# The fifth block's taps issued singly behind the mixing, in the state-space slots of a five-stage network

### Which function is being tuned?

```python
zxbcdt = jnp.einsum('blc,pc->blp', h, wi)
z, xBC = zxbcdt[..., :512], zxbcdt[..., 512:1152]
dt = jax.nn.softplus(zxbcdt[..., -8:] + dtb)
xBC = causal depthwise convolution of xBC over time, 4 taps
xBC = jax.nn.silu(xBC + cb)
xs, Bm, Cm = xBC[..., :512], xBC[..., 512:576], xBC[..., 576:]
...
s = s * dA_t + (dt_t * x_t) * B_t      # scan over time, 8 heads
y = einsum(s, C_t) + d_skip * xs
y = y * silu(z)
y = y * rsqrt(mean(y * y) + EPS) * nw
h = einsum('bld,cd->blc', y, wo)
```

### What does the change do?

In slot 2, VectorE's three taps of the fifth block (index 4) are issued one by one: the first behind `weigh` (the mixing), the two others in slot 3 behind `decay_inter`. The activation of that block moves behind `finish` (sum and gating of y), and its tanh on ScalarE behind `copy_yT` and `scale_h` of the slot before. The operations and their sizes stay the same.

```diff
# ScalarE, in each slot
-                    if a.i == 3:
-                        tanh_chunk(ahead, 4)
                     if k > 0 or begun:
                         copy_yT(before)
                     if k > 0 and before.l == 0:
                         scale_h(before)
+                    if a.i == 3:
+                        tanh_chunk(ahead, 4)
# VectorE
+            def tap(a, o, k):
+                if k == 0:
+                    dve.wait_ge(S["chunk_in"], a.chunks(o))
+                    dve.wait_ge(S["halo_in"], a.steps())
+                    dve.sem_inc(passed["dve"], 1)
+                else:
+                    dve.wait_ge(S[f"conv{k}"], a.chunks(o))
+                m = (o - 1) % CHUNKS
+                nc.vector.scalar_tensor_tensor(out=block_of(a, o), in0=raw[:, o, :, k:k + P], scalar=cw[:, a.l, m, k:k + 1], in1=block_of(a, o),
+                                               op0=ALU.mult, op1=ALU.add).then_inc(S[f"conv{k + 1}"], 1)
+
             def convolve(a, o):
...
+                for k in range(TAPS - 1):
+                    tap(a, o, k)
# VectorE, in each slot
                     if a.i == 2:
                         convolve(ahead, 2)
                     elif a.i == 3:
+                        tap(ahead, 4, 1)
+                        tap(ahead, 4, 2)
                         activate(ahead, 3)
+                    finish(a)
+                    if a.i == 3:
                         activate(ahead, 4)
-                    finish(a)
...
                     if a.i == 1:
                         convolve(ahead, 1)
-                    elif a.i == 2:
-                        convolve(ahead, 4)
                     weigh(to_come)
+                    if a.i == 2:
+                        tap(ahead, 4, 0)
```

More of the change, by code:

```diff
@@ L733, in dt_out @@
                 nc.vector.tensor_tensor(a_tok[a.q][:, :, :], dt_a[:, :, :], a_neg[:, a.l, :].unsqueeze(1).broadcast_to([P, QUAD, HEADS]), ALU.mult).then_inc(S["a_ready"], 1)
-            def convolve(a, o):
[L736 to L744, removed]
+            def tap(a, o, k):
[8 more added lines that the diff above has]
+                                               op0=ALU.mult, op1=ALU.add).then_inc(S[f"conv{k + 1}"], 1)
+            def convolve(a, o):
+                for k in range(TAPS - 1):
+                    tap(a, o, k)
             def activate(a, o):
```

### What does the profiler show before the change?

How to read it: one execution, slowest core, us unless ns; L and a number is a source line. 1 busy time by engine, 2 the same in 40 slices (tenths; PEclk the granted TensorE clock), 3 DMA queues, 4 the chain that set the end, 5 groups by cost and what they waited for, 6 DMA issues and landing times. The chain is left out here.

```text
span 5095.2 us, 53454 instructions
## 1 busy us (share of the span) xinstructions
PE 4147.1 (81%) x16373; PEld 2594.5 (51%) x16373; DVE 3069.2 (60%) x4585; ACT 1338.3 (26%) x2497; POOL 1932.6 (38%) x1382
## 2 busy tenths in 40 slices
PE   6999999999999998899968422204888849999999
PEld 3555555555555555466655221102444426666666
DVE  5666676767676767444454799996777722221222
ACT  3444444444444444122212000000000012222222
POOL 3555555555555555000000289825787500000000
PEclk9999999999999999899977655556898969999999
DMA  3000000000000000111000100010001100000000
GB/s 99 5 5 5 5 5 5 5 7 5 5 5 5 5 5 5 40 37 45 29 7 0 66 17 0 0 8 5 7 7 7 5 34 9 12 8 8 8 8 12
DMA packets 91648, 71.14 MB, mean 14 GB/s; under 512 B 34327, under 2 KB 85339, under 8 KB 90971
## 3 DMA queue, kind: packets, MB, share of 16 engines
q1 hardware_dynamic: 80090, 65.10, 4.4%
q0 software_dynamic: 11264, 2.91, 1.0%
HBM read 49.88 MB, written 9.44 MB: 12 GB/s over the span
## 5 line engine op out<-in xcount | busy, mean ns | idle before, releaser
L1929 PE MATMUL se_b<-se_spread,se_is_lane 128*128 128x512 f32 (+1 forms) x1056 | 465.6, 581 | 115.7 <-DVE se_spread L1852 115.7
L2217 DVE SCALAR_TENSOR_TENSOR m_z<-m_by,m_gate_in,m_z 128x256 f32<-128x256 f32 x256 | 123.9, 484 | 672.9 <-PE m_by L2129 672.9
L620 POOL TENSOR_TENSOR x_skip<-x_tok,d_half 128x512 f32<-128x512 f32 x129 | 163.9, 1270 | 793.6 <-ACT x_tok L514 793.6
L2120 PE MATMUL m_bh<-m_tokT,gs_w 128*128 128x512 f32 x1024 | 453.7, 596 | 0.0
L2129 PE MATMUL m_by<-gs_w,m_hid 128*128 128x256 f32 x2048 | 452.6, 379 | 0.0
L2129 PEld LDWEIGHTS m_by<-gs_w,m_hid 128*128 128x128 f32 x2048 | 386.7, 190 | 65.2 <-issue 15.3
L741 DVE SCALAR_TENSOR_TENSOR x_act<-raw,cw,x_act 128x512 f32<-128x512 f32 x396 | 383.0, 968 | 9.3
L1929 PEld LDWEIGHTS se_b<-se_spread,se_is_lane 128*128 128x128 f32 x1056 | 204.0, 207 | 309.0 <-issue 309.0
L335 PEld LDWEIGHTS bank<-x_dt,mix 128*128 128x128 f32 x2048 | 272.5, 214 | 168.0 <-issue 168.0
L335 PE MATMUL bank<-x_dt,mix 128*128 128x64 f32 x2048 | 289.7, 302 | 68.3 <-issue 68.3
L269 PE MATMUL bank<-hT,w_in 128*128 128x512 f32 x660 | 308.0, 606 | 5.5 <-DVE z_gate L756 4.8
(11 more groups left out here) (335 smaller groups left out, 7870.3 us busy)
## 6 DMA issues: line engine op xcount, KB each, us to landing
m_w<-in_W SPq DMA_DIRECT2D x32, 512.0 KB, 4.3
bc_act<-bc SPq DMA_DIRECT2D x132, 64.0 KB, 2.1
X<-in_x SPq DMA_DIRECT2D x8, 1024.0 KB, 11.0
out<-X SPq DMA_DIRECT2D x16, 512.0 KB
gs_edge<-in_edges SPq DMA_DIRECT2D x1, 4096.0 KB
te_b_word<-in_edges SPq DMA_DIRECT2D x1, 4096.0 KB, 22.5
gs_w<-in_W SPq DMA_DIRECT2D x8, 512.0 KB
se_src_row<-gs_src_rows,se_src_at POOLq DMA_INDIRECT x176
```

The costliest lines, as they stand in the source:

```text
L1929: mm = nc.tensor.matmul(bank[i][:, 0:w], is_lane[u][:, c, :], row[:, o:o + w], start=False, stop=False, skip_group_check=True)
L2120: mm = nc.tensor.matmul(bank_h[g % 2][:, :], w1[:, e, k, m * P:(m + 1) * P], tokT[:, k, :], start=(k == 0), stop=(k == KC - 1))
```

### How fast was the old version?

| what | value |
|---|---|
| time, median of 3 runs (lowest to highest) | 5096.24 us (5090.08 to 5097.88) |
| profiled execution's own time, and its span | 5097.06 us, 5095.2 us |
| state-space stage, 60 to 2040 us: TensorE busy, VectorE busy, granted clock | 1881.41 us, 1370.75 us, 0.95 |
| mixing product on VectorE (L780), mean of one | 1217 ns |
| activation product on VectorE (L748, 128x512), mean of one | 811 ns |
| second half of the decays' exponential (L523) in one third slot | 1030.11 to 1030.70 us |
| GpSimd ahead of its addition in the same slot: x_end, root (two), rise, halo | begins at 1030.33 us, ends at 1036.18 us |

### What was predicted before the run?

TensorE, 95% busy, was taken as the state-space stage's limit. Over 16 steps of each kind the gain was 70 to 95 us if the clock holds, almost nothing otherwise; 48 us was taken, giving 5048 us, range 4995 to 5090.

### What happened to the run time?

About level: a run takes 0.35% less time than it did.

The kernel after the change takes 5075.29 us (median of 7 runs, 5067.28 to 5084.02) against 5096.24 us before. The ratio is 0.9965, with a 95% interval of 0.9953 to 0.9977: 21 us faster, where 48 us were forecast. All of it lies in the state-space stage. In the profiled executions its last turning of blocks (L293) began at 2026.4 us before and at 2000.9 us after, 25.5 us earlier, and the spans differ by 25.3 us.

The account below looks back on a forecast made before the run.

Parts of the forecast that it names:

- The old wait would nearly vanish: State-space stage, TensorE ahead of the mixing's eight products: 64.0 us in all, nearly gone once three taps move behind the mixing.
- A new wait would arise ahead of the turning, for the activation behind the sum: TensorE, before turning the next step's blocks: a new wait of 1.8 to 2.5 us, yet turning starts 3.1 to 3.9 us earlier.
- The sum would wait for GpSimd's addition: End of a step: the sum waits for GpSimd's addition, ended at 1037.85; sum and product (1.4 us), activation (0.7 us) follow.
- The other layer's steps would gain by the same reckoning: Other layer's steps: turning at 1099.9 to 1100.6 against 1101.93, a gain of 1.3 to 2.0 us.
- The clock would give back somewhat over half of its loss: After the old wait, TensorE's clock at 0.60 costs 3.4 us; 70 to 95 us gained if it holds, somewhat over half taken.
- The way to slower that was named: State-space steps: activation 2 us per step beyond the old start and the clock falls as well, 5140 us; slower 0.06.

### Why was the prediction wrong?

The main cause of the measured outcome: the change took away a TensorE wait and most of the low clock behind it, but put a longer wait in another place. Before, TensorE idled 68.3 us in all ahead of the mixing's products and then ran them and the projection out at the low clock. After, it idles 82.4 us ahead of the turning of the next step's first blocks, until VectorE has activated the fifth block. With that activation moved ahead of the sum again, and GpSimd's `rise` (a product over eight heads that ran beside the taps) cut to one head, which leaves out work, the kernel took 4995.92 us instead of 5075.29 us. That is how much the new wait ate.

- *The old wait would nearly vanish.* Right. The mixing no longer stood behind three taps, and the wait went from 68.3 us to 11.6 us in all.
- *A new wait would arise ahead of the turning, for the activation behind the sum.* The place is right, the size is not. Forecast were 1.8 to 2.5 us in one layer's steps. For the other's the forecast amounts to 0.5 to 1.2 us: turning at 1099.9 to 1100.6, where TensorE at the full clock would have come near 1099.4 (1101.93, less 1.0 us of the old wait and 1.5 us that the projection lost to the low clock). That is about 48 us of new waits over 16 steps of each kind. Measured were 2.90 us in a step of the first kind and 2.45 us in one of the second, 82.4 us in all.
- *The sum would wait for GpSimd's addition, whose chain the change doesn't shorten much; the taps (1 us each) and activations (0.7 us) fit in ahead of it.* This step failed. In a step of either layer read from the trace after the change, the addition was done 1.9 us before the sum began; in the first layer's step GpSimd's chain had become 1.5 us shorter (6.0 us instead of 7.5 us), as the taps no longer ran beside its start. VectorE held the sum itself, because in that step its two last taps took 1.8 us each and an activation 1.5 us beside GpSimd's work. By these times a sum begun at the addition's end would have brought the turning some 1.9 us earlier (an estimate), two thirds of the wait of 2.90 us. Cutting the `rise` alone brought the taps from 3.66 to 2.42 us together and the kernel to 5018.3 us, while the same cut in the kernel before left it at 5096.74 us.
- *The other layer's steps would gain by the same reckoning, with a shorter wait.* The same step failed there: VectorE had no idle time between the mixing and the fifth block's activation. The forecast wait, at most 1.2 us, was less than half of the measured 2.45 us.
- *The clock would give back somewhat over half of its loss.* Right in kind, and here the forecast was too low: matmul time in the stage fell by about 59 us. In the kernel before, the eight products of the projection out (L326) ran slow in all 32 steps, 2.99 to 3.73 us instead of 1.95 us; after, the fall shows behind 16 of the 31 new waits, at L307, and it is shorter. Behind one wait of 2.90 us the granted clock was 1.00 over the next 7 us; behind another of 2.98 us it was 0.66 over the next 5 us (stretch, its length, busy time by engine, granted clock):

```profile
1031.10:1038.00 6.90, 6.15 (x23) 2.88 (x24) 3.33 (x6) 3.08 (x7) 4.85 (x5) 1.00 0.03 8
...
968.00:973.00 5.00, 5.00 (x12) 2.26 (x13) 1.91 (x4) 1.81 (x5) 3.17 (x5) 0.66 0.00 0
```

Nor do equal waits have equal effects: two of 2.45 us in successive steps were followed by 2.07 and by 1.13 us for the pair at L307. So the length of the wait alone doesn't sort the falls. Why the new waits drop the clock less often than the old ones stays open: no run isolated it.

The sum, split into its two parts: waits were forecast to fall by about 12 us (from 60 us, 16 times 2.54 and 1.22 us, to the 48 us of new waits) and grew by 29 us; the clock, forecast at about 36 us (the gain of 48 less 12), gave 59 us. The two errors have opposite signs and partly cancel. That the time, 5075.29 us, lies in the stated range is owed to that and is luck: without the better clock the longer waits alone would have made the kernel slower. The way to slower that was named, an activation 2 us per step beyond the old start, did not come; its price of 5140 us was also too low, as 2 us in each of 32 steps make 64 us.

The Trainium skill, page "SBUF — State Buffer", section "Who interferes with whom", says that a VectorE instruction with two inputs in SBUF contends with a GpSimd instruction that reads SBUF, and that one with at most one SBUF input, outside the two-port modes, doesn't. The traces agree. Taps and activations read two SBUF tensors; beside GpSimd a tap took 1.8 us and an activation 1.5 us, where others of the same step took 0.74 and 0.69 us. The decay of the state's part of y (L790), with one input in PSUM, took 0.69 us beside the very same `rise`.

### What carries over to other kernels?

When work moves behind the operation that the limiting engine waits for, follow that work to its own next reader: here the same engine, TensorE, needed it some 5 us later and waited longer. Cost moved operations by what will run beside them in the new place, not by their mean in the old one. And put the operation that the limiting engine reads next ahead of those that it reads later; that alone was worth 39 us here.

### What did the runs show of the hardware?

VectorE and GpSimd slow each other where they run side by side. One line with one shape, 128x512, in one step of the kernel after (minimum, median, maximum ns of the fifth block's three taps; the two longer taps stand beside GpSimd's `rise` and addition):

```profile
L743 DVE SCALAR_TENSOR_TENSOR x_act<-raw,cw,x_act x3: 745/1784/1842, 1022.6 to 1025.7; 128x512 f32<-128x512 f32 x3
```

GpSimd pays as well: the `rise` took 2.33 us in that step and 1.90 us in others, the state decay 1.49 us beside the activation and 1.04 us in the kernel before (median of 64). With the `rise` cut to one head the last two taps took 2.42 us together instead of 3.66 us, but the activation stayed at 1.52 us, since the state decay moved along with it: taking one neighbour away brought the next one up.
